# A small matrix product's share of a sum, moved from TensorE to VectorE (attention layer and mixture of experts on 8 cores)

## The chip, the cores and the metric

The kernel runs on one Trainium2 chip, on 8 cores, each with 2 of the 16 sequences of the batch. No core speaks with another. The time is that of the slowest core in device microseconds; lower is better. A core has five engines: TensorE (PE, with its weight loads PEld), VectorE (DVE), ScalarE (ACT), GpSimd (POOL) and SyncE (SP, which here only issues DMA transfers). Each runs its own list of instructions in order, and they wait for each other by semaphores.

## The reference, cut to what matters

The layer is a pre-norm attention (16 heads of 8, LoRA weights) followed by a mixture of 8 experts, of which each token takes the best two. The second half, per token `n`:

```python
xf = layernorm(x1).reshape(b * t, c)                       # c = 128, 2 x 512 tokens a core
probs = softmax(xf @ gate_w + gate_b)                      # 8 experts
gates, expert_idx = top_k(probs, 2)
h = relu(einsum('nc,ech->neh', xf, w1) + b1)               # h = 256
expert_out = einsum('neh,ehc->nec', h, w2) + b2            # b2: (8, 128)
weights = einsum('nk,nke->ne', gates, one_hot(expert_idx, 8))
out = x1 + einsum('ne,nec->nc', weights, expert_out)
```

So b2 enters as `sum over e of weights[n, e] * b2[e, :]`, for every token.

## The kernel before, in words

**Tiling.** A batch `b` (0 or 1 on each core) has 512 tokens: 128 partitions times `QT` = 4 tiles of tokens. `X1[b]`, `acc[b]` (the same memory as `x_in[b]`) and `xn[b]` hold token rows, 128 x 4 x 128 values. `weight[b]` has the gate's weights, 128 x 4 x 8, zero where an expert is not among the two. PSUM has 8 banks of 128 x 512.

**Stages.** The slots `t` = 0 to 39 (`SLOTS`) are the attention of both batches; the gate of batch 0 and the hidden layers of its experts 0 and 1 are made in slots 36 to 38. Then a loop over `n` from 2 to 17 makes the experts' part: expert number `n` runs from 0 to 15, 0 to 7 for batch 0 and 8 to 15 for batch 1. In turn `n` of that loop
- PE makes `hidden(n)` (6 products, L723 to L725), then perhaps a small product of the table `SMALL_AFTER_HIDDEN`, then `expert_out(n - 2)` (16 products, L834), then perhaps a small product of the table `SMALL_AFTER_OUT`;
- ACT applies ReLU to the two halves of the hidden layer (L976);
- DVE adds the output of expert `n - 2`, times the weight, to the rows of its batch (`add_expert`, L1104: four scalar_tensor_tensor of 128 x 128, one for each tile of tokens).

The outputs have three banks in turn (`Y_RING`), so `expert_out(n)` waits until expert `n - 3` is added.

**Small products.** They go through one shared bank, `SMALL_BANK`, one after the other. `small_filled` counts those that PE has written and `small_emptied` those that an engine has read; `fill(name)` makes PE wait until the one before is read. In the experts' part the attention of batch 1 is still to be finished in this way: "ctx1_0" after `hidden(2)` and "ctx1_1" after `expert_out(0)` turn the context (L597) and DVE reads them in `scale_ctx(1, 0)` and `scale_ctx(1, 1)` (a reciprocal, L1035, and a product into `full`, L1036); "attn1" and "out1" are the output projection, which `add_out(1)` adds to `X1[1]`; DVE norms the sum (`token_scales`, `normalise`, L989 to L1018); "x2_1" turns it (L550), ACT copies it, and `split_x(1)` splits it into a rounded part and a rest (L1049, L1051), which `hidden(8)` waits for. "gate1" is the gate of batch 1.

**b2.** The DRAM array `b2` is 32 x 512, laid out so that one product of the turned weights `wT[b]` (32 x 128) with it gives the b2 sum of all four token tiles. PE turns `weight[b]` ("wT0", "wT1", L611), ACT copies it into `wT[b]` (`copy_weights_turned`, L865), PE makes the product ("b2_0", "b2_1", L616, two passes of 128 x 512), and DVE adds the bank to `acc[b]` (`add_b2`, L1113): for batch 0 in turn 8, for batch 1 in turn 13. The array is loaded at the start of SP's queue (L371, 64 KB).

**The order on DVE around the change.** In slot 38 `early_relu(1)` and `gate_weights(0)`. In turn 2 `scale_ctx(1, 0)`, `add_expert(0)`, `scale_ctx(1, 1)`. In turn 4 `add_expert(2)`, `add_out(1)`, `token_scales`, `normalise`. In turn 7 `split_x(1)`, `gate_logits(1)`, `add_expert(5)`. In turn 8 `add_b2(0)`, `gate_weights(1)`, `add_expert(6)`. In turn 13 `add_b2(1)`. `link` is a wait for the instruction before it on the same engine.

Of the kernel before, what the change touches and what calls it, by code (L numbers as in the profile page):

```python
# [28 lines left out]
P = 128  # L29
# [7 lines left out]
E = 8  # L37
# [44 lines left out]
PROBS_RING = 3  # L82
W1_BEHIND, W2_BEHIND = (1, 2), (3, 4, 5, 6)

# [20 lines left out]
SMALL_AFTER_HIDDEN = {2: "ctx1_0", 7: "gate1"}  # L105
SMALL_AFTER_OUT = {2: "ctx1_1", 3: "attn1", 4: "out1", 5: "wT0", 6: "x2_1", 7: "b2_0", 10: "wT1", 12: "b2_1"}
SMALL_IN_DRAIN = [n for t in range(STEPS, SLOTS) for n in small_in_slot(t)]
# [63 lines left out]
def layer(nc, d, out):  # L171
    with ExitStack() as ctx:
# [3 lines left out]
        def sem(name):  # L176
            return ctx.enter_context(nc.semaphore(name))
# [57 lines left out]
        b1 = sb("b1", [P, E * FC])  # L235
        b2 = sb("b2", [QT * E, S])
        wT = [sb(f"wT{b}", [QT * E, P]) for b in range(B)]
        gate_w = sb("gate_w", [P, E])
# [18 lines left out]
        x_loaded = [sem(f"x{b}_loaded") for b in range(B)]  # L257
        w1_in, w2_in, gate_in, b_in = sem("w1_in"), sem("w2_in"), sem("gate_in"), sem("b_in")
        small_filled, small_emptied = sem("small_filled"), sem("small_emptied")
        cleared = sem("cleared")  # L260
# [97 lines left out]
        def _(sp):  # L358
# [11 lines left out]
            sp.dma_start(b1[:, :], d["b1T"]).then_inc(b_in, 16)  # L370
            sp.dma_start(b2[:, :], d["b2"]).then_inc(b_in, 16)  # L371

            place_group(sp, 1)

            for k in range(STEPS // QT):
# [7 lines left out]
                if k + 2 < GROUPS:  # L383
                    place_group(sp, k + 2)
                if k in W1_BEHIND:
                    e = slice(W1_BEHIND.index(k) * E // len(W1_BEHIND), (W1_BEHIND.index(k) + 1) * E // len(W1_BEHIND))
                    sp.dma_start(w1[:, e, :], d["w1"][e].rearrange("e c h -> c e h")).then_inc(w1_in, 16)
# [130 lines left out]
        def _(pe):  # L518
# [46 lines left out]
            def pass_small(name):  # L565
                kind, _, rest = name.partition("_")
                b = int(name[-1]) if kind in ("x2", "b2") else int(kind[-1])
                small = small_of(name)
# [36 lines left out]
                elif kind == "x2":  # L605
                    fill(name)
                    last = turn(small, xn[b], normalised, QT * (b + 1))
                elif kind.startswith("wT"):
                    fill(name)
                    pe.wait_ge(weight_ready, b + 1)  # L610
                    last = pe.transpose(small[0:QT * E, 0:P], weight[b][:, :, :].rearrange("p q e -> p (q e)"), ident[:, :])  # L611
                elif kind == "b2":

                    fill(name)
                    pe.wait_ge(b_in, 16 * 2)
                    last = pe.matmul(small, wT[b][:, :], b2[:, :], start=True, stop=True)  # L616
                else:
                    fill(name)
                    pe.wait_ge(gate_in, 16 * 2)
                    last = tokens_times(small, xnT[b], gate_w[:, :], E)  # L620
# [228 lines left out]
        def _(act):  # L849
# [12 lines left out]

            def copy_weights_turned(b):
                act.wait_ge(small_filled, small_before(f"wT{b}") + 1)
                act.activation(wT[b][:, :], small_of(f"wT{b}")[0:QT * E, 0:P], ACT.Copy).then_inc(small_emptied, 1)  # L865

            def first_lo_rows(part):
# [92 lines left out]

            act.wait_ge(b_in, 16 * 2)
            for n in range(Y_LAG, EXPERTS):
                if n == 4:
                    copy_small("attn1", attnT)
                if n == 6:
                    copy_weights_turned(0)
                if n == 7:
                    copy_small("x2_1", xnT[1][:, :])
                if n == 11:
                    copy_weights_turned(1)  # L970
                for m in range(FC * n, FC * (n + 1)):
# [10 lines left out]
        def _(dve):  # L982
# [70 lines left out]
            def early_relu(n):  # L1053
                for m in range(FC * n, FC * (n + 1)):
                    dve.wait_ge(hidden_ready, m + 1)
                    dve.wait_ge(b_in, 16 * 2)
                    dve.tensor_scalar(h(m), hidden_bank(m), chunk_bias(m), 0.0, ALU.add, ALU.max).then_inc(early_h_ready, 1)
# [50 lines left out]

            def add_b2(b, n):

                dve.wait_ge(small_filled, small_before(f"b2_{b}") + 1)
                dve.wait_ge(y_added, n + 1)
                dve.tensor_tensor(acc[b][:, :, :], small_of(f"b2_{b}").rearrange("p (q c) -> p q c", q=QT), acc[b][:, :, :], ALU.add)\  # L1113
                   .then_inc(small_emptied, 1)
                dve.wait_ge(small_emptied, small_before(f"b2_{b}") + 1)

# [31 lines left out]
            for t in range(SLOTS):  # L1148
# [18 lines left out]
                if t == 38:  # L1167
                    gate_weights(0)

            for n in range(Y_LAG, EXPERTS + Y_LAG):  # L1170
# [5 lines left out]
                if n == 8:  # L1176
                    add_b2(0, n - Y_LAG - 1)
                    gate_weights(1)
                if n == 13:
                    add_b2(1, n - Y_LAG - 1)  # L1180
                add_expert(n - Y_LAG)
                if n == 2:
                    scale_ctx(1, 1)
# [82 lines left out]
```

## Time and profile before

| | us |
|---|---|
| runs of the kernel before | 173.34, 174.4, 189.76 (median 174.4) |
| the profiled execution's own time | 171.76 |
| its span, slowest core (the others 167.8 and up) | 169.7 |
| busy in it: PE | 161.8 |
| DVE | 125.3 |
| ACT | 107.1 |
| POOL | 34.3 |

The profile is of one execution, on its slowest core (core 6). The span goes from the first instruction to the last; the time has 2.1 us more around it. "Busy" is the time in which an engine had an instruction in work. `L834` is line 834 of the kernel. A row of a timeline is a run of like instructions: its start, its length from the first start to the last end, and in brackets how long the engine was idle before it and who ended that. Matmuls overlap each other, so the step from one start to the next says more of PE's pace than a duration does. Windows give the granted clock of TensorE as a share of the full one (1.00 is 2.4 GHz, 0.50 is 1.2 GHz).

### The profile page before, as it was taken

Reading aid. Unit: us, or ns where it says so; the run is one execution under the profiler, and the core shown is the slowest. Engines: PE = TensorE matmul, PEld = TensorE weight load, DVE = VectorE, ACT = ScalarE, POOL = GpSimd, SP = SyncE. Lnnn points to the kernel's source line nnn. Section 1 sums busy time; section 2 is a strip of 40 time slices with the busy share of each in tenths; the row PEclk is TensorE's granted clock in tenths of the full one; section 3 lists DMA queues with packets and bytes.
Section 4 is the critical chain, followed back from the end, with each engine's and each line's share of the span. In section 5 each row is a group of like instructions: output and inputs, shape, how many; then the busy total and the mean of one; then the engine's idle time right before and its main releaser. Section 6 shows DMA issues by size and latency. Waiting matters only on the chain.

```text
span 169.7 us, 3375 instructions; the slowest of 8 cores (167.8 to 169.7 us)
## 1 busy us (share of the span) xinstructions
PE 161.8 (95%) x1280; PEld 95.5 (56%) x1280; DVE 125.3 (74%) x274; ACT 107.1 (63%) x206; POOL 34.3 (20%) x53
## 2 busy tenths in 40 slices
PE   6799999999998999899998999999999999999993
PEld 2343545433443344334453335569999888997892
DVE  1886999999998999999899923385288594233534
ACT  3241757999999899996969997443434434533420
POOL 8714447766101941010000100000000000000000
PEclk9978999999999999999999999999999999999999
DMA  4450113404233221403120000000000000100001
GB/s 119 115 119 2 45 47 70 155 18 118 93 95 125 74 86 49 113 19 98 45 68 4 6 0 4 0 0 0 6 0 0 0 4 0 62 0 4 0 0 62
DMA packets 8242, 7.75 MB, mean 46 GB/s; under 512 B 1793, under 2 KB 6337, under 8 KB 8162
## 3 DMA queue, kind: packets, MB, share of 16 engines
q1 hardware_dynamic: 7744, 6.54, 13.6%
q0 software_dynamic: 192, 0.92, 2.1%
q8 instruction: 10, 0.16, 0.4%
q10 hardware_dynamic: 290, 0.07, 0.2%
q14 instruction: 6, 0.05, 0.1%
HBM read 4.12 MB, written 0.52 MB: 27 GB/s over the span
## 4 chain that ended last, share of the span: by engine, by line
PE 84%; DVE 8%; ACT 3%; DMA 2%; issue 1%; DVEq 0%
PE PS L700 18%; PE PS L679 16%; PE PS L834 16%; PE PS L723 5%; PE PS L725 4%; PE PS L724 4%; PE PS L664 4%; DVE rowmax L1028 3%; PE PS L653 3%; PE PS L730 2%; DMA x_in<-in_x 2%; PE PS L555 2%; PE PS L633 2%; ACT probs L904 2%; PE PS L550 1%; PE PS L561 1%
## 5 line engine op out<-in xcount | busy, mean ns | idle before, releaser
L1028 DVE TENSOR_REDUCE rowmax<-PS 128x2 f32<-128x1024 f32 x64 | 74.1, 1219 | 2.9 <-PE PS L664 2.4
L904 ACT ACTIVATE probs<-PS 128x512 f32<-128x512 f32 x128 | 67.8, 595 | 6.4 <-PE PS L679 5.4
L700 PE MATMUL PS<-probs,V 128*32 128x256 f32 x512 | 40.7, 391 | 1.7 <-ACT full L919 1.7
L679 PE MATMUL PS<-Qst,Kst 32*128 32x512 f32 x128 | 36.9, 495 | 0.2 <-DVE full L1036 0.2
L976 ACT ACTIVATE probs<-PS,b 128x512 f32<-128x512 f32 x28 | 19.2, 688 | 21.9 <-PE PS L725 21.5
L664 PE MATMUL PS<-Kst,Qst 32*128 32x512 f32 x128 | 32.0, 494 | 0.0
L1104 DVE SCALAR_TENSOR_TENSOR x_in<-PS,weight,x_in 128x128 f32<-128x128 f32 x56 | 15.8, 344 | 19.5 <-PE PS L834 19.4
L679 PEld LDWEIGHTS PS<-Qst,Kst 32*128 32x128 f32 x128 | 16.1, 181 | 23.5 <-issue 13.3
L834 PEld LDWEIGHTS PS<-w,probs 128*128 128x128 f32 x224 | 26.8, 192 | 1.0
L834 PE MATMUL PS<-w,probs 128*128 128x128 f32 x224 | 27.0, 275 | 0.0
L700 PEld LDWEIGHTS PS<-probs,V 128*32 128x32 f32 x512 | 10.3, 108 | 17.7 <-ACT probs L904 13.4
L664 PEld LDWEIGHTS PS<-Kst,Qst 32*128 32x128 f32 x128 | 12.0, 181 | 4.4 <-issue 3.1
L723 PE MATMUL PS<-whole_hi,w_hi 128*128 128x512 f32 x32 | 14.0, 439 | 0.0
L492 POOL TENSOR_TENSOR nm_lo<-nm_whole,nm_hi 16x128 fp32r<-16x128 f32 x8 | 3.6, 447 | 50.2 <-ACT nm_hi L895 50.2
L725 PE MATMUL PS<-whole_hi,w_lo 128*128 128x512 f32 x32 | 12.7, 397 | 0.0
L724 PE MATMUL PS<-whole_lo,w_hi 128*128 128x512 f32 x32 | 12.7, 395 | 0.0
L730 PE MATMUL PS<-warmer 128*128 128x512 bf16 x27 | 9.2, 459 | 1.7 <-DVE warmer L984 1.4
L723 PEld LDWEIGHTS PS<-whole_hi,w_hi 128*128 128x128 f32 x32 | 6.0, 189 | 3.5 <-issue 2.3
L725 PEld LDWEIGHTS PS<-whole_hi,w_lo 128*128 128x128 f32 x32 | 6.0, 188 | 1.4
L724 PEld LDWEIGHTS PS<-whole_lo,w_hi 128*128 128x128 f32 x32 | 6.1, 190 | 0.7
L446 POOL TENSOR_TENSOR whole_lo<-full,whole_hi 128x512 fp32r<-128x512 f32 x4 | 5.1, 1272 | 4.8 <-ACT whole_hi L882 4.7
L861 ACT ACTIVATE xnT<-PS 128x512 f32<-128x512 f32 x4 | 2.4, 598 | 5.5 <-PE PS L550 5.5
(115 smaller groups left out, 142.0 us busy)
## 6 DMA issues: line engine op xcount, KB each, us to landing
w<-in_w SPq DMA_DIRECT2D x2, 512.0 KB, 4.5
w<-in_w SPq DMA_DIRECT2D x4, 256.0 KB, 3.1
Kst<-whole_hi SPq DMA_DIRECT2D x14, 64.0 KB, 2.1
Qst<-whole_hi SPq DMA_DIRECT2D x14, 64.0 KB, 2.1
x_in<-in_x SPq DMA_DIRECT2D x2, 256.0 KB, 5.4
Kst<-whole_lo SPq DMA_DIRECT2D x7, 64.0 KB, 2.1
Qst<-whole_lo SPq DMA_DIRECT2D x7, 64.0 KB, 2.2
WT<-in_WT SPq DMA_DIRECT2D x1, 256.0 KB, 6.6
```

Of the source, the lines that this page charges most:

```text
L664: pe.matmul(PS[:, j, :], Qst[b][rows, g, q * P:(q + 1) * P], Kst[b][rows, g, :], start=True, stop=True)\
L679: pe.matmul(st_bank(J * w + i), Kst[b][rows, g, q * P:(q + 1) * P], Qst[b][rows, g, :], start=True, stop=True).then_inc(st_ready, 1)
L700: last = pe.matmul(ctx_bank[32 * j:32 * j + 32, queries], values[:, at:at + 32], probs[:, w % PROBS_RING, j, queries], start=first, stop=l ...
L723: pe.matmul(bank, w1_hi[:, e, cols], x_hi[b], start=True, stop=False)
L724: pe.matmul(bank, w1_hi[:, e, cols], x_lo[b], start=False, stop=False)
L725: pe.matmul(bank, w1_lo[:, e, cols], x_hi[b], start=False, stop=True).then_inc(hidden_ready, 1)
L730: pe.matmul(PS[:, bank, :], warmer[:, 0:P], warmer[:, :], start=True, stop=True)
L834: last = pe.matmul(bank[:, q * C:(q + 1) * C], h(FC * n + c)[:, q * P:(q + 1) * P], w2[:, FC * e + c, :], start=c == 0, stop=c == FC - 1)
L904: act.activation(probs[:, w % PROBS_RING, B_HEADS[i], :], st_bank(n), ACT.Exp)\
L976: act.activation(h(m), hidden_bank(m), ACT.Relu, bias=chunk_bias(m)).then_inc(h_ready, 1)
L1028: dve.reduce_max(rowmax[k % 2][:, 2 * p:2 * p + 2, q], PS[:, 2 * p:2 * p + 2, :], AX_X).then_inc(max_taken, 1)
L1104: last = dve.scalar_tensor_tensor(out=acc[b][:, q, :], in0=PS[:, bank, q * C:(q + 1) * C], scalar=weight[b][:, q, e:e + 1], in1=before[:, ...
```

## The change

The b2 sum is no longer a product on PE. The array `b2` goes to every partition (`b2_all`, 128 x 8 x 128 values, 512 KB written), by a broadcasting DMA that SP issues behind the last piece of the maxima (`k` = 7). A new `add_share(b, e, to)` does on DVE what one expert's b2 adds: four scalar_tensor_tensor of 128 x 128, rows of `b2_all` times the token's weight plus the rows of `to`, and a wait for the last. There are 16 shares. Four of batch 0 (`SHARES_AHEAD`) go into `X1[0]` right behind `gate_weights(0)` in slot 38 (`shares_of_x1`). The other twelve stand in `SHARES_AFTER`, by turn, behind the turn's `add_expert`: for batch 0 one in turn 3, one in turn 5 and two in turn 6, for batch 1 two in turn 9 and one each in turns 10 to 15. The small products "wT0", "wT1", "b2_0", "b2_1", ACT's two copies and DVE's two `add_b2` are gone, and the early load of `b2` too.

```diff
-W1_BEHIND, W2_BEHIND = (1, 2), (3, 4, 5, 6)
+W1_BEHIND, W2_BEHIND, B2_BEHIND = (1, 2), (3, 4, 5, 6), 7
...
-SMALL_AFTER_OUT = {2: "ctx1_1", 3: "attn1", 4: "out1", 5: "wT0", 6: "x2_1", 7: "b2_0", 10: "wT1", 12: "b2_1"}
+SMALL_AFTER_OUT = {2: "ctx1_1", 3: "attn1", 4: "out1", 6: "x2_1"}
+
+
+SHARES_AHEAD = 4
+SHARES_AFTER = {3: [(0, 4)], 5: [(0, 5)], 6: [(0, 6), (0, 7)], 9: [(1, 0), (1, 1)], 10: [(1, 2)], 11: [(1, 3)], 12: [(1, 4)],
+                13: [(1, 5)], 14: [(1, 6)], 15: [(1, 7)]}
...
-        b2 = sb("b2", [QT * E, S])
-        wT = [sb(f"wT{b}", [QT * E, P]) for b in range(B)]
+        b2_all = sb("b2_all", [P, E, C])
...
-            sp.dma_start(b2[:, :], d["b2"]).then_inc(b_in, 16)
...
+                if k == B2_BEHIND:
+                    sp.dma_start(b2_all[:, :, :].rearrange("p e c -> p (e c)"), d["b2"].broadcast_to([P, E * C])).then_inc(b2_in, 16)
...
-                elif kind.startswith("wT"):
-                    fill(name)
-                    pe.wait_ge(weight_ready, b + 1)
-                    last = pe.transpose(small[0:QT * E, 0:P], weight[b][:, :, :].rearrange("p q e -> p (q e)"), ident[:, :])
-                elif kind == "b2":
-
-                    fill(name)
-                    pe.wait_ge(b_in, 16 * 2)
-                    last = pe.matmul(small, wT[b][:, :], b2[:, :], start=True, stop=True)
...
-                if n == 6:
-                    copy_weights_turned(0)
...
-                if n == 11:
-                    copy_weights_turned(1)
...
-            def add_b2(b, n):
-
-                dve.wait_ge(small_filled, small_before(f"b2_{b}") + 1)
-                dve.wait_ge(y_added, n + 1)
-                dve.tensor_tensor(acc[b][:, :, :], small_of(f"b2_{b}").rearrange("p (q c) -> p q c", q=QT), acc[b][:, :, :], ALU.add)\
-                   .then_inc(small_emptied, 1)
-                dve.wait_ge(small_emptied, small_before(f"b2_{b}") + 1)
+            def add_share(b, e, to):
+
+                for q in range(QT):
+                    last = dve.scalar_tensor_tensor(out=to[:, q, :], in0=b2_all[:, e, :], scalar=weight[b][:, q, e:e + 1],
+                                                    in1=to[:, q, :], op0=ALU.mult, op1=ALU.add)
+                link(last)
+
+            def shares_of_x1(b):
+
+                dve.wait_ge(b2_in, 16)
+                dve.wait_ge(weight_ready, b + 1)
+                for e in range(SHARES_AHEAD):
+                    add_share(b, e, X1[b])
...
                 if t == 38:
                     gate_weights(0)
+                    shares_of_x1(0)
...
                 if n == 8:
-                    add_b2(0, n - Y_LAG - 1)
                     gate_weights(1)
-                if n == 13:
-                    add_b2(1, n - Y_LAG - 1)
                 add_expert(n - Y_LAG)
+                for b, e in SHARES_AFTER.get(n, ()):
+                    dve.wait_ge(weight_ready, b + 1)
+                    dve.wait_ge(y_added, n - Y_LAG + 1)
+                    add_share(b, e, X1[b] if n - Y_LAG < E * b else acc[b])
```

The waits on `b_in` fall from 32 to 16 everywhere, as only `b1` counts there now.

## Rows read from the trace of the kernel before

**Rows 1.** Spans of the cores and mean granted TensorE clock.

```profile
core 1: 169.0 us, clock 0.990
...
core 5: 169.5 us, clock 0.990
core 6: 169.7 us, clock 0.990
```

**Rows 2.** The page: busy shares of the engines, and the chain by engine.

```profile
PE 161.8 (95%) x1280; PEld 95.5 (56%) x1280; DVE 125.3 (74%) x274; ACT 107.1 (63%) x206; POOL 34.3 (20%) x53
...
PE 84%; DVE 8%; ACT 3%; DMA 2%; issue 1%; DVEq 0%
```

**Rows 3.** What PE waited for, whole span: in total, times, longest.

```profile
PE PS L700 <- ACT full L919: 1.7, 3, 0.6
...
PE PS L550 <- DVE xn L1018: 1.2, 1, 1.2
```

**Rows 4.** Timeline of PE, 133 to 154 us: start, length, engine, line, operation.

```profile
133.18 2.03 PE L834 MATMUL PS<-w,probs 128*128 128x128 f32 x16
...
136.19 0.50 PE L723 MATMUL PS<-whole_hi,w_hi 128*128 128x512 f32 x1
...
142.58 0.48 PE L723 MATMUL PS<-whole_hi,w_hi 128*128 128x512 f32 x1
...
145.88 0.48 PE L723 MATMUL PS<-whole_hi,w_hi 128*128 128x512 f32 x1
...
147.36 1.95 PE L834 MATMUL PS<-w,probs 128*128 128x128 f32 x16
149.07 0.48 PE L723 MATMUL PS<-whole_hi,w_hi 128*128 128x512 f32 x1
...
153.47 0.50 PE L723 MATMUL PS<-whole_hi,w_hi 128*128 128x512 f32 x1
```

**Rows 5.** Timeline, all engines, 114 to 116 us, around "ctx1_0" and "ctx1_1".

```profile
114.41 0.19 DVE L1087 SCALAR_TENSOR_TENSOR weight<-rank,gates 128x32 f32<-128x32 f32 x1
114.52 0.35 DVE L1035 RECIPROCAL inv<-PS 128x32 f32<-128x32 f32 x1
114.90 0.42 DVE L1036 TENSOR_TENSOR full<-PS,inv 128x256 f32<-128x256 f32 x1
...
115.90 0.60 PE L597 MATMUL PS<-ident,full 128*128 128x128 f32 x4
```

**Rows 6.** Timeline of DVE, 123 to 133 us (brackets: idle before, its end).

```profile
123.36 1.12 DVE L1104 SCALAR_TENSOR_TENSOR x_in<-PS,weight,x_in 128x128 f32<-128x128 f32 x4 [2.50 <-PE PS L834]
...
125.11 0.87 DVE L989 BATCH_NORM_STATS2 stats<-X 128x6 f32<-128x128 f32 x4
...
128.22 1.12 DVE L1018 TENSOR_SCALAR xn<-X,mv,nr 128x128 f32<-128x128 f32 x4
129.25 1.12 DVE L1104 SCALAR_TENSOR_TENSOR x_in<-PS,weight,x_in 128x128 f32<-128x128 f32 x4
...
131.79 0.43 DVE L1049 CAST whole_hi<-xnT 128x512 fp32r<-128x512 f32 x1
132.26 0.69 DVE L1051 TENSOR_TENSOR whole_lo<-xnT,whole_hi 128x512 fp32r<-128x512 f32 x1
```

**Rows 7.** The page's groups: busy, mean ns of one, of `add_expert`.

```profile
L1104 DVE SCALAR_TENSOR_TENSOR x_in<-PS,weight,x_in 128x128 f32<-128x128 f32 x56 | 15.8, 344 | 19.5 <-PE PS L834 19.4
```

**Rows 8.** Timeline, all engines, at 78 us: a DVE end that frees PE.

```profile
77.52 0.42 DVE L1036 TENSOR_TENSOR full<-PS,inv 128x256 f32<-128x256 f32 x1
...
78.00 0.58 PE L679 MATMUL PS<-Qst,Kst 32*128 32x512 f32 x2
```

**Rows 9.** Timeline of SP's DMA issues: the last piece of the maxima.

```profile
96.14 0.52 SPq L381 DMA_DIRECT2D Qst<-nm_lo  x1
```

**Rows 10.** DMA issues: KB each, and us to landing.

```profile
w<-in_w SPq DMA_DIRECT2D x2, 512.0 KB, 4.5
```

**Rows 11.** Stretch 11 to 12 us: busy times, granted clock, DMA share, GB/s.

```profile
11.00:12.00 1.00, 1.00 (x4) 0.35 (x2) 0.70 (x6) 0.76 (x1) 0.07 (x1) 0.50 0.00 0
```

More of the change, by code:

```diff
@@ L258, in layer @@
         w1_in, w2_in, gate_in, b_in = sem("w1_in"), sem("w2_in"), sem("gate_in"), sem("b_in")
+        b2_in = sem("b2_in")
         small_filled, small_emptied = sem("small_filled"), sem("small_emptied")
@@ L566, in pass_small @@
                 kind, _, rest = name.partition("_")
-                b = int(name[-1]) if kind in ("x2", "b2") else int(kind[-1])
+                b = int(name[-1]) if kind == "x2" else int(kind[-1])
                 small = small_of(name)
@@ L861, in copy_small @@
                 act.activation(to, small_of(name), ACT.Copy).then_inc(small_emptied, 1)
-            def copy_weights_turned(b):
-                act.wait_ge(small_filled, small_before(f"wT{b}") + 1)
-                act.activation(wT[b][:, :], small_of(f"wT{b}")[0:QT * E, 0:P], ACT.Copy).then_inc(small_emptied, 1)
             def first_lo_rows(part):
@@ L959, in _ @@
                     exp_logits(0)
-            act.wait_ge(b_in, 16 * 2)
+            act.wait_ge(b_in, 16)
             for n in range(Y_LAG, EXPERTS):
@@ L1055, in early_relu @@
                     dve.wait_ge(hidden_ready, m + 1)
-                    dve.wait_ge(b_in, 16 * 2)
+                    dve.wait_ge(b_in, 16)
                     dve.tensor_scalar(h(m), hidden_bank(m), chunk_bias(m), 0.0, ALU.add, ALU.max).then_inc(early_h_ready, 1)
@@ L1246 @@
     arrays["w2"] = ffn("w2")
-    per_token_tile = np.zeros((QT, E, QT, C), ffn("b2").dtype)
-    for q in range(QT):
-        per_token_tile[q, :, q, :] = ffn("b2")
-    arrays["b2"] = per_token_tile.reshape(QT * E, S)
+    arrays["b2"] = ffn("b2").reshape(1, E * C)
     for name in ("ident", "slopes", "consts"):
```

## The prediction

> **What bounds the kernel now.** I read five views. First the spans and clocks of the cores: they lie close together, and the slowest are those whose mean clock is 0.990 [rows 1]. Then the page's shares: PE (TensorE) is busy for 95% of the span and DVE (VectorE) for 74%, and 84% of the chain that ended last is PE, 8% DVE [rows 2]. Then what PE waited for: over the whole span the longest entries are 1.7 us in three waits and one of 1.2, none of them in the experts' part [rows 3]. So from the first expert to the last the path is PE's instruction stream itself, in the order in which it is written, and an edit is worth what it takes out of that stream or what wait it puts into it.
>
> The fourth view is PE's timeline in the experts' part [rows 4]. One expert (six hidden matmuls, sixteen output matmuls) has a period of 149.07 - 145.88 = 3.19 us. DVE has one task per expert there, the four instructions of `add_expert`, 1.12 us. On average DVE has about 2 us free in each period, and that is where the change means to put its work. The question is whether it is free at the places where the shares are put. The fifth view, DVE's timeline around 112 to 116 us and 124 to 136 us, says no: in these two stretches DVE has hardly a gap [rows 5, 6].
>
> **What is removed.** On PE, two transposes of the weights and two b2 products.
> - Transpose: a period with one is 145.88 - 142.58 = 3.30 us, without 3.19 [rows 4]. 0.11 us each, 0.22 together.
> - The second product: the period with it is 153.47 - 149.07 = 4.40 us, 1.21 more than 3.19 [rows 4]. The first: from the start of expert 5's output to the next hidden product 136.19 - 133.18 = 3.01 us, against 149.07 - 147.36 = 1.71 without it, so 1.30 [rows 4].
> - Together 0.22 + 1.21 + 1.30 = 2.73 us of PE's stream. All of it is on the path.
>
> The two copies on ScalarE and the two `add_b2` on DVE go too. PE's stream covers both (nothing of PE waits for these engines there), so they count nothing.
>
> **What is added: the price of a share.** A share is four scalar_tensor_tensor of 128x128 with every operand in SBUF, and then a wait for the last. That form is not in the trace. The nearest rows are the four of `add_expert` (one operand in PSUM) and the four tensor_scalar of `normalise` (SBUF to SBUF with per-partition scalars): 1.12 us for four in both [rows 6]. To it comes the chain's wait: in `scale_ctx` the second instruction of a chain starts at 114.90, the first ends at 114.52 + 0.35 = 114.87, so 0.03 to 0.05 with the rounding [rows 5]. I take 1.12 + 0.05 = 1.17 us. Bounds: below, four bn_stats of the same 128x128 in 0.87 us, so with the wait about 0.91 a share [rows 6]; above, no overlap of neighbours at all, four times the mean 0.344 us of `add_expert`'s [rows 7] and the wait, so 1.41. The value is that of the two rows whose form is closest. Sixteen shares are 18.7 us of DVE.
>
> The rule that speaks for a lower price: the Trainium skill, VectorE: DVE Perf Modes, section on the TRN2 errata, gives 58 + elements cycles for SBUF to SBUF and 120 + elements for PSUM to SBUF, which at 0.96 GHz is an estimated 0.19 against 0.26 us for 128 elements. The trace agrees with 0.26 for the PSUM form, but shows 0.26 for `normalise`, which reads SBUF; by the page a share would be 0.82 us and the sum 3.07 - 7 x 0.35 = about 0.6 us.
>
> **First place: `shares_of_x1(0)`, right behind `gate_weights(0)`.** In the program's order DVE's next task after the weights is `scale_ctx(1, 0)`; today it starts at 114.52 and ends at 115.32. PE has finished expert 0's output and starts the transposes of "ctx1_1" at 115.90; these need the same bank, so PE waits in `fill` for `scale_ctx(1, 0)` to have read it [rows 5]. The slack is 115.90 - 115.32 less the 0.06 us from a DVE end to PE's start (77.52 + 0.42 = 77.94 to 78.00 [rows 8]), 0.52 us. Now four shares stand ahead of it. They begin at 114.64, when the weights are written (114.41 + 0.19, and 0.04), and take 4 x 1.17 = 4.68; `scale_ctx` starts at 119.32 and ends at 120.12, and PE goes on at 120.18. **PE stands still for 4.28 us.** Queued behind "ctx1_1" on PE are hidden product 3, expert 1's output and the whole rest: the order is fixed, nothing can pass. Since PE had no idle time later in which to catch up, the whole amount stays.
>
> **Shares 4 to 7 of the first batch, and `split_x(1)`.** All times here are in the old frame, that is without the 4.28 us. Share (0, 4) behind expert 1 is free: DVE idles there for 2.5 us before 123.36 [rows 6]. Then comes `add_out(1)` and the norm of the second batch, which ends at 128.22 + 1.12 = 129.34 and in which DVE falls behind: expert 3 is added at 129.25 with no idle time ahead of it. Now share (0, 5) follows it, 130.41 to 131.58; expert 4 is added till 132.70; shares (0, 6) and (0, 7) run to 135.08; and only then `split_x(1)`, which today starts at 131.79 and takes 1.16 us till 132.95 (132.26 + 0.69) [rows 6]. It ends at 136.24, and hidden product 8, the first of the second batch, can start at 136.30. Without the transpose and the b2 product PE would like to start it at 133.18 - 0.11 + 1.71 = 134.78. **A second stop of 1.52 us.** What would be late next is the second batch's gate (`gate_logits(1)`, ScalarE's exponential, `gate_weights(1)`): it holds back only `add_expert`, and PE needs an addition only three experts later, because the outputs have three banks.
>
> **Shares of the second batch.** Behind experts 7 to 13, 1.12 + 1.17 = 2.29 us in a period of 3.19; only behind expert 7 are there two (3.46 us), and the next period takes the rest up. Experts 14 and 15 have none, so the last additions and the last store stand as they do. Cost 0; if that cover were gone it would be 1.17 us each.
>
> **The DMA.** b2 is now 512 KB spread over the partitions, on SP's queue behind the last pieces of the maxima (the last issued at 96.14 [rows 9]), so at about 96.7. A load of 512 KB lands in 4.5 us [rows 10], so it is there at about 101.2, 13 us before its first use. Nothing but the stores stands behind it on SP. The pieces ahead of it are ahead in the queue as well, and the 256 KB load that stood behind such pieces has made PE wait for nothing. The early 64 KB load that goes away was not waited for. Cost 0 for both.
>
> **Sum by work and waits**: 4.28 + 1.52 - 2.73 = **+3.07 us**. By the low price of a share (0.26 less, four and three shares on the path) 1.04 and 0.78 less: +1.25. By the high price (0.24 more) +4.75.
>
> **TensorE's clock.** It comes on top. In this trace the granted clock of core 6 falls to half (the 1.2 GHz level) at 11 us [rows 11], in the kernel's first part. Ahead of it PE had small products with pauses between them; the longest on this core, for the first batch's norm, is 1.2 us [rows 3]. Three cores (1, 5, 6) have a mean clock of 0.990 [rows 1]: 1% of 169.7 us is 1.7 us of lost clock, or about 3.4 us at half. So pauses much lighter than 4.28 us were followed by a fall on three cores of eight. Once PE resumes in a stretch that it bounds itself, 3.4 us at half clock cost 1.7 us. I take one such stretch, 1.7; bounds 0 (it holds) and 3.4 (one behind each stop, on the slowest core). The Trainium skill, TensorE: Matmul & The Clock Gate, section on the clock gate, says that the throttled state is the default and that activity releases it. That speaks against this change; the dip in [rows 11] agrees.
>
> So 3.07 + 1.7 = +4.8 us. The profiled execution's own time is 171.76 us (span 169.7), which gives **176.5** for one like it. Two of the three runs shown are 173.34 and 174.4, 1.6 and 2.6 us above the profiled one, so I put 2.0 on it: **178.5 us**.
>
> **Rivals and chances.** About 2% (3.5 us) is what a measurement of this kernel can tell from no change.
> - A, both stops and one low stretch, +4.8: chance 0.50. A2, a low stretch behind the second stop as well, +6.5, 180.2 us: 0.17. For it: the slowest of eight cores counts, and a pause of 1.2 us was followed by a fall on core 6. Against: the second stop is short, and the work around it is dense.
> - B, the clock holds through both stops, +3.07, 176.8 us, within 2%: 0.16. For it: only three of the eight cores show the dip at the start. Against: 4.28 us is far longer than any of those.
> - D, a share costs 0.91 us or less because it reads no PSUM: +1.25, 175.0 us, or 176.7 with a low stretch. Within 2%. Against: `normalise` reads no PSUM either and has 1.12. 0.12.
> - E, the other side: the shares cost PE nothing and the removed 2.73 us is pure gain, 171.76 + 2.0 - 2.73 = 171.0 us. It decides where DVE's four shares fit into the slack of 0.52 us ahead of "ctx1_1", 0.13 us a share, or where PE isn't at that wait yet. For it: DVE's mean load of 74%. Against: every row there. 0.05.
>
> Faster by over 2%: 0.02 (E alone gives only 1.6%); within 2%: 0.31 (B, D and most of E); slower: 0.67 (A, A2). The range goes from D without a clock loss, 175.0, to 182.0, near A2 with the high price of a share (171.76 + 2.0 + 4.75 + 3.4 = 181.9).
>
> **What the new profile would show.** PE idle for about 4.3 us ahead of "ctx1_1" with DVE's `full` (L1036) as releaser, and for 1.5 us ahead of hidden product 8 with `whole_lo` as releaser; four shares of 1.12 us each and 0.04 between them; periods of 3.19 us with no step of 4.40; a granted clock of half behind the first stop. I am wrong if a share takes well under 1 us, if one of the stops is missing, if the clock stays whole on the slowest core, or if the second batch's shares make PE wait.

## The result and the profile after

The changed kernel takes 178.69 us in the median of four runs (178.25 to 179.0), the kernel before 174.03 us on the same chip. The ratio is 1.030, 95% interval 1.026 to 1.034: it is **slower by 3%**, about 5 us. The ratio leaves out slow executions, such as the one of 189.76 us of the kernel before.

| | before | after |
|---|---|---|
| the profiled execution's own time, us | 171.76 | 178.55 |
| span of the slowest core, us | 169.7 (core 6) | 176.7 (core 0) |
| busy: PE / DVE, us | 161.8 / 125.3 | 162.4 / 142.0 |

The page of the changed kernel, engines' busy shares and the chain by engine, against [rows 2]:

```profile
PE 162.4 (92%) x1272; PEld 96.6 (55%) x1274; DVE 142.0 (80%) x336; ACT 106.7 (60%) x204; POOL 34.3 (19%) x53
...
PE 69%; DVE 19%; issue 3%; DMA 3%; ACT 3%; SPq 0%; DVEq 0%
```

DVE's part of the chain has risen from 8 to 19%: the path now leaves PE for DVE at several places. PE's busy time did not fall, although eight of its instructions are gone. What PE waited for says where (in all, times, longest), against [rows 3]:

```profile
PE PS L603 <- DVE full L1025: 4.2, 1, 4.2
...
PE PS L720 <- DVE whole_lo L1040: 1.4, 1, 1.4
...
PE PS L676 <- DMA Qst<-nm_lo: 0.4, 1, 0.4
```

Three waits that the kernel before does not have. The first is "ctx1_1" waiting for `scale_ctx(1, 0)`, the second hidden product 8 waiting for `split_x(1)`. On all eight cores they are 4.2 and 1.4 us. The third, for the last piece of the maxima (`nm_lo`), was not forecast: 0.3 to 0.4 us on every core, ahead of the experts' part.

DVE around the first stop (timeline, core 0):

```profile
116.12 0.19 DVE L1076 SCALAR_TENSOR_TENSOR weight<-rank,gates 128x32 f32<-128x32 f32 x1
116.43 4.67 DVE L1101 SCALAR_TENSOR_TENSOR X<-b_all,weight,X 128x128 f32<-128x128 f32 x16
121.13 0.36 DVE L1024 RECIPROCAL inv<-PS 128x32 f32<-128x32 f32 x1
121.52 0.42 DVE L1025 TENSOR_TENSOR full<-PS,inv 128x256 f32<-128x256 f32 x1
```

Four shares are one row, 16 instructions in 4.67 us, and the next task starts 121.13 - 116.43 = 4.70 us after they did: 1.175 us a share, against 1.17 in the forecast.

PE at the same place, and where the later stages begin (timeline, core 0), against [rows 4, 5]:

```profile
115.82 1.95 PE L831 MATMUL PS<-w 128*128 128x128 f32 x16
122.00 1.12 PE L603 MATMUL PS<-ident,full 128*128 128x128 f32 x4 [4.23 <-DVE full L1025]
...
125.18 1.95 PE L831 MATMUL PS<-w 128*128 128x128 f32 x16
...
139.69 0.95 PE L561 MATMUL PS<-gate_w,xnT 128*128 128x8 f32 x8
...
143.93 0.50 PE L720 MATMUL PS<-whole_hi,w_hi 128*128 128x512 f32 x1 [1.40 <-DVE whole_lo L1040]
...
167.74 5.52 PE L831 MATMUL PS<-w,probs 128*128 128x128 f32 x48
```

The same places in the kernel before that [rows 4, 5] do not show (timeline, core 6):

```profile
114.11 1.95 PE L834 MATMUL PS<-w 128*128 128x128 f32 x16
...
117.74 1.95 PE L834 MATMUL PS<-w 128*128 128x128 f32 x16
...
132.37 0.95 PE L555 MATMUL PS<-gate_w,xnT 128*128 128x8 f32 x8
...
161.35 5.52 PE L834 MATMUL PS<-w,probs 128*128 128x128 f32 x48
```

From these starts comes a ledger of the experts' part. In its first line, for instance, 122.00 - 115.82 = 6.18 stands against 115.90 - 114.11 = 1.79.

| stretch of PE's stream | before | after | difference |
|---|---|---|---|
| output of expert 0 to "ctx1_1" | 1.79 | 6.18 | +4.39 |
| "ctx1_1" to output of expert 1 | 1.84 | 3.18 | +1.34 |
| to "gate1" | 14.63 | 14.51 | -0.12 |
| "gate1" to hidden product 8 | 3.82 | 4.24 | +0.42 |
| to the last three outputs (48 products in one row) | 25.16 | 23.81 | -1.35 |
| these to the end of the span | 8.35 | 8.96 | +0.61 |
| sum | 55.59 | 60.88 | +5.29 |

The two spans differ by 176.7 - 169.7 = 7.0 us; the other 1.71 us lie ahead of the ledger, where expert 0's output begins at 115.82 instead of 114.11 us.

The second line is the clock. "ctx1_1" and the six hidden products behind it take 3.18 us instead of 1.84. The granted clock of cores 0 and 1 around it (windows; the third number from the right is the granted clock):

```profile
120.00:122.00 2.00, 0.00 (x0) 0.00 (x1) 1.93 (x7) 0.00 (x0) 0.00 (x0) 0.85 0.00 0
122.00:124.00 2.00, 2.00 (x7) 1.81 (x8) 1.76 (x6) 0.00 (x0) 0.00 (x0) 0.50 0.00 0
124.00:126.00 2.00, 2.00 (x12) 1.73 (x12) 0.00 (x0) 1.31 (x2) 0.00 (x0) 0.79 0.00 0
```

```profile
118.00:120.00 2.00, 1.16 (x5) 1.17 (x6) 1.79 (x7) 0.00 (x0) 0.00 (x0) 0.50 0.00 0
120.00:122.00 2.00, 2.00 (x6) 1.51 (x6) 0.77 (x2) 0.69 (x1) 0.00 (x0) 0.50 0.00 0
122.00:124.00 2.00, 2.00 (x10) 1.90 (x9) 0.00 (x0) 0.69 (x1) 0.00 (x0) 0.50 0.03 8
```

On core 0 PE fell to 1.2 GHz while it stood still and came back about 2.8 us after it had resumed. On core 1 (the second fence) it was still at half level when the products of expert 1 ran. Every one of the eight cores fell behind the first stop, none behind the second. The loss, taken as what the two stretches from "ctx1_1" to "gate1" have above the 1.84 and 14.51 us of a whole clock, is 1.34 us on core 0 and 2.58 on core 7, 2.0 in the mean.

The end of the ledger, +0.61, is DVE's (timeline of core 0):

```profile
169.78 1.13 DVE L1093 SCALAR_TENSOR_TENSOR x_in<-PS,weight,x_in 128x128 f32<-128x128 f32 x4 [0.81 <-DVE x_in L1101]
171.01 1.14 DVE L1101 SCALAR_TENSOR_TENSOR x_in<-b_all,weight,x_in 128x128 f32<-128x128 f32 x4
172.19 2.36 DVE L1093 SCALAR_TENSOR_TENSOR x_in<-PS,weight,x_in 128x128 f32<-128x128 f32 x8
```

Share (1,7) at 171.01 stands between the addition of expert 13 and that of 14. The last row shows experts 14 and 15 added with no idle time ahead of them: PE's outputs were there already.

### The profile page after: what moved, and what is told of

Its sections match the earlier page's. It is cut to its first block, busy times and chain, and to the rows that moved or that the text cites. A ratio compares the mean times of both kernels' runs of the same rounds, so it can differ in the third digit from the quotient of the medians.

```text
span 176.7 us, 3429 instructions; the slowest of 8 cores (174.0 to 176.7 us)
## 1 busy us (share of the span) xinstructions
PE 162.4 (92%) x1272; PEld 96.6 (55%) x1274; DVE 142.0 (80%) x336; ACT 106.7 (60%) x204; POOL 34.3 (19%) x53
## 4 chain that ended last, share of the span: by engine, by line
PE 69%; DVE 19%; issue 3%; DMA 3%; ACT 3%; SPq 0%; DVEq 0%
PE PS L697 16%; PE PS L676 15%; PE PS L831 10%; PE PS L720 4%; PE PS L661 4%; PE PS L721 3%; PE PS L722 3%; DVE rowmax L1017 3%; DVE x_in L1093 3%; PE PS L650 3%; DVE X L1101 2%; DVE x_in L1101 2%; DMA x_in<-in_x 2%; PE PS L630 2%; PE PS L727 2%
## 5 line engine op out<-in xcount | busy, mean ns | idle before, releaser
L965 ACT ACTIVATE probs<-PS,b 128x512 f32<-128x512 f32 x28 | 19.2, 688 | 26.4 <-PE PS L722 26.0
L720 PE MATMUL PS<-whole_hi,w_hi 128*128 128x512 f32 x32 | 14.6, 455 | 1.4 <-DVE whole_lo L1040 1.4
L1101 DVE SCALAR_TENSOR_TENSOR x_in<-b_all,weight,x_in 128x128 f32<-128x128 f32 x40 | 11.4, 347 | 1.0
L1101 DVE SCALAR_TENSOR_TENSOR X<-b_all,weight,X 128x128 f32<-128x128 f32 x24 | 6.8, 348 | 0.4
L603 PE MATMUL PS<-ident,full 128*128 128x128 f32 x16 | 3.0, 320 | 4.2 <-DVE full L1025 4.2
```

What stands on the lines that cost most here:

```text
L720: pe.matmul(bank, w1_hi[:, e, cols], x_hi[b], start=True, stop=False)
L965: act.activation(h(m), hidden_bank(m), ACT.Relu, bias=chunk_bias(m)).then_inc(h_ready, 1)
L1101: last = dve.scalar_tensor_tensor(out=to[:, q, :], in0=b2_all[:, e, :], scalar=weight[b][:, q, e:e + 1], in1=to[:, q, :], op0=ALU.mult, op ...
```

## The experiments

The ratios are to the kernel before on the same chip, with 95% intervals. Where a difference is under 1% the rows decide, since apart from what the clock does the stretches of the ledger repeat within 0.05 us on all cores of a kernel, the last one within 0.2 (`e9_pool` is the exception).

The changed kernel itself was run again beside them (`e0_change`) and has a ratio of 1.024 (1.017 to 1.030) there, against 1.030 in the result, so two ratios from different chips can't be told apart at half a per cent. A steadier measure is the mean of the eight cores' spans instead of the slowest one. Over the runs that the ratios take, in us (the differences are of the unrounded means):

| kernel | mean span | the kernel before on that chip | difference |
|---|---|---|---|
| `e0_change` | 175.1 | 168.9 | +6.2 |
| `e5_early_dma` | 174.9 | 168.9 | +6.0 |
| `e1_ahead_late` | 168.7 | 168.5 | +0.2 |
| `e2_warm` | 172.9 | 168.5 | +4.4 |
| `e3_split_first` | 173.3 | 168.5 | +4.8 |
| `e4_last_early` | 174.5 | 168.5 | +6.0 |
| `e7_delay_only` | 175.1 | 168.5 | +6.6 |
| `e8_no_b2` | 166.6 | 168.5 | -2.0 |
| `e6_spread` | 167.6 | 168.9 | -1.3 |
| `e10_fitted` | 166.2 | 168.5 | -2.4 |
| `e9_pool` | 171.0 | 168.9 | +2.1 |

### The first stop

`e1_ahead_late` moves the four early shares and nothing else.

```diff
-SHARES_AHEAD = 4
+SHARES_AHEAD = 0
-SHARES_AFTER = {3: [(0, 4)], 5: [(0, 5)], 6: [(0, 6), (0, 7)], 9: ...
+SHARES_AFTER = {3: [(0, 4)], 5: [(0, 5)], 6: [(0, 6), (0, 7)], 8: [(0, 0), (0, 1), (0, 2), (0, 3)], 9: ...
```

> The changed kernel with its four early shares (0,0) to (0,3) moved from slot 38 to turn 8, behind the addition of expert 6; all else as it is. Theory (the four early shares make PE wait before ctx1_1, and the wait lets the clock fall): no wait of PE for L1025 there, no stretch of half clock behind it; 4.4 us of wait and 1.3 to 2.5 us of clock gone, so 5.7 to 6.9 us less than the changed kernel, about 172 to 173 us. The wait before hidden product 8 stays at about 1.4 us. Rival 1 (the clock falls for another cause, such as the small products themselves): only 4.4 us less, about 174.3. Rival 2 (DVE is the bound of the whole part, the shares cost wherever they stand): PE waits elsewhere, at the three output banks, and the time stays above 177.

Measured: 172.89 us, ratio 1.003 (0.999 to 1.008). From the output of expert 0 to "ctx1_1" it is 1.79 us again, from there to expert 1's output 1.84, to "gate1" 14.51; no core shows a low clock there. PE on core 4 (timeline):

```profile
115.11 1.95 PE L831 MATMUL PS<-w 128*128 128x128 f32 x16
116.90 0.60 PE L603 MATMUL PS<-ident,full 128*128 128x128 f32 x4
```

Against the change's 1.030 that is 2.7%, about 4.7 us, less than the 5.7 to 6.9 expected and by the slowest core's time alone nearer to rival 1. But the rows show 4.39 us of stop and the whole loss of the clock gone, and the mean span is 6.2 - 0.2 = 6.0 us lower, so rival 1 is out. Why the slowest core gains less than the mean one is taken up at the end. The 18.7 us of DVE work are not in themselves what makes the kernel slow; most of the loss is four shares at one place.

`e7_delay_only` is the other way round: the kernel before, with nothing removed, and 16 such instructions in front of `scale_ctx(1, 0)`. Its tile is cleared once in slot 32.

```diff
                 if t == 38:
                     gate_weights(0)
+                    dve.wait_ge(weight_ready, 1)
+                    for e in range(4):
+                        for q in range(QT):
+                            last = dve.scalar_tensor_tensor(out=spare[:, q, :], in0=ident[:, :], scalar=weight[0][:, q, e:e + 1],
+                                                            in1=spare[:, q, :], op0=ALU.mult, op1=ALU.add)
+                        link(last)
```

> The kernel before with nothing removed, and with sixteen scalar_tensor_tensor of 128x128 (four groups with a wait behind each, into a tile that nothing reads) on DVE behind gate_weights(0), where the changed kernel has its four early shares. Theory (the first stop and the clock behind it are the work of these four shares alone): PE waits 4.2 us for scale_ctx before ctx1_1, the granted clock is half behind it on every core, and the time is 4.4 + 1.3 to 2.6 us = 5.7 to 7.0 us above the kernel before, ratio 1.033 to 1.040. Rival (the stop is hidden in the kernel before by other work and only the removal of the b2 products bares it): ratio under 1.01.

Measured: 179.82 us, ratio 1.042 (1.036 to 1.048), a little above the expected 1.033 to 1.040, which its interval overlaps. What PE waited for on core 0:

```profile
PE PS L598 <- DVE full L1037: 4.1, 1, 4.1
```

The stretch to "ctx1_1" is 6.09 us, 4.30 more than before. Behind it 1.4 to 2.6 us are lost at half clock, again on all eight cores. The delay alone gives the stop and the fall, and it raises the mean span by 6.6 us.

### What the clock costs

`e2_warm` lets PE work on nothing during the stop.

```diff
                 expert_out(n - Y_LAG)
+                if n == 2:
+                    keep_warm(19, 3)
                 if n in SMALL_AFTER_OUT:
```

> The changed kernel with 19 bf16 products of 128x512 into an unused bank on PE, between the output of expert 0 and ctx1_1, where PE now stands still; they take about 19 x 0.21 = 4.0 of the 4.4 us and their result is not used. Theory (the clock's fall behind the stop is a cost of its own, 1.3 to 2.5 us a core): the stop of the useful stream stays at about 4.4 us, the granted clock stays whole behind it, and the time falls by 1.3 to 2.5 us, to about 176.2 to 177.4. Rival (PE at half clock is hidden behind DVE, the fall costs nothing): same as the changed kernel within 0.4 us.

Measured: 175.79 us, ratio 1.021 (1.015 to 1.027), where the change has 1.030 (1.026 to 1.034) and 1.024 in its second measurement. By the ratios the gain is not shown, so it rests on the rows and on the mean span, which is 6.2 - 4.4 = 1.8 us lower. The time lies just under the expected 176.2 to 177.4, which was reckoned from another chip. PE on core 1, timeline and one window:

```profile
114.00 1.95 PE L831 MATMUL PS<-w 128*128 128x128 f32 x16
115.79 4.26 PE L727 MATMUL PS<-warmer 128*128 128x512 bf16 x19
120.18 0.66 PE L603 MATMUL PS<-ident,full 128*128 128x128 f32 x4
```

```profile
120.00:122.00 2.00, 1.88 (x11) 1.60 (x11) 1.84 (x7) 0.43 (x1) 0.00 (x0) 1.00 0.04 8
```

The useful stream stands just as long (120.18 - 114.00 = 6.18 us), and the granted clock stays 1.00. From "ctx1_1" to expert 1's output it is 1.89 us on every core, and 14.51 to "gate1", where the changed kernel has up to 3.48 and 15.46. The stretches behind it are the same in both kernels, so nothing hid the loss: of the stop's price about 2 us were the clock, and the rival (half clock hidden behind DVE) is out.

### The second stop

`e3_split_first` moves three shares behind `split_x(1)`.

```diff
-SHARES_AFTER = {3: [(0, 4)], 5: [(0, 5)], 6: [(0, 6), (0, 7)], 9: ...
+SHARES_AFTER = {3: [(0, 4)], 8: [(0, 5), (0, 6), (0, 7)], 9: ...
```

> The changed kernel with shares (0,5), (0,6) and (0,7) moved from turns 5 and 6 to turn 8, behind the split of x2_1. Theory (second stop, 3 shares x 1.17 us on the chain that ends in split_x(1)): the wait of PE for whole_lo before hidden product 8 is gone, 1.4 to 1.7 us less, about 177.1. The first stop stays at 4.2 us. Rival (PE would wait there for something else, the norm chain itself, since the removed b2 product had covered it): less than 0.5 us is gained.

Measured: 176.43 us, ratio 1.025 (1.019 to 1.031), too near 1.030 for a verdict by time. By the rows it is clear (PE, core 4):

```profile
138.32 0.95 PE L561 MATMUL PS<-gate_w,xnT 128*128 128x8 f32 x8
139.13 2.03 PE L831 MATMUL PS<-w,probs 128*128 128x128 f32 x16
140.91 0.48 PE L720 MATMUL PS<-whole_hi,w_hi 128*128 128x512 f32 x1
```

140.91 - 138.32 = 2.59 us (2.60 on core 0) against 4.24, and no wait for `whole_lo`. The second stop costs 4.24 - 2.60 = 1.64 us; the mean span is 6.2 - 4.8 = 1.4 us lower.

### The end

`e4_last_early` moves one share.

```diff
-SHARES_AFTER = {..., 12: [(1, 4)], 13: [(1, 5)], 14: [(1, 6)], 15: [(1, 7)]}
+SHARES_AFTER = {..., 12: [(1, 4), (1, 7)], 13: [(1, 5)], 14: [(1, 6)]}
```

> The changed kernel with the last share (1,7) moved from turn 15 to turn 12, which then has two. Theory (behind expert 13 PE makes outputs at 1.79 us each, DVE needs 1.13 + 1.17 + 1.13 us for two additions and the share, so it is late at the end): the last additions end 0.65 us earlier against PE's last output, 0.65 us less. Rival (the last half-output of expert 15 sets the end anyway): less than 0.2 us.

Measured: 177.66 us, ratio 1.034 (1.030 to 1.037); by time nothing is gained against 1.030. In its profiled execution the clock's loss behind the first stop is 1.6 to 2.8 us a core, which differs from run to run by more than is looked for here. The end itself is as expected (DVE, core 0):

```profile
167.89 1.13 DVE L1093 SCALAR_TENSOR_TENSOR x_in<-PS,weight,x_in 128x128 f32<-128x128 f32 x4 [0.82 <-DVE x_in L1101]
169.62 2.40 DVE L1093 SCALAR_TENSOR_TENSOR x_in<-PS,weight,x_in 128x128 f32<-128x128 f32 x8 [0.60 <-PE PS L831]
```

DVE waits for PE again ahead of the last two experts, and from the last row of outputs to the end it is 8.30 to 8.42 us on all cores, 0.6 less than the 8.96 to 9.04 of the change. A gain of 0.6 us is shown by the rows alone; neither the time nor the mean span, which scatter by the clock's fall, show it.

### The third wait

SP's issues of the last two pieces of the maxima, kernel after, core 0, against [rows 9]:

```profile
96.86 0.53 SPq L385 DMA_DIRECT2D Qst<-nm_hi  x1
97.82 0.53 SPq L385 DMA_DIRECT2D Qst<-nm_lo  x1
98.40 0.43 SPq L390 DMA_DIRECT2D b_all<-in_b  x1
```

The second comes 0.96 us behind the first, where the seven pairs before them are 0.6 to 0.7 apart, and the load of b2 is issued only after both. `e0_change` is the changed kernel again, as a yardstick, and `e5_early_dma` gives SP one more small DMA at the place where the load of b2 was.

```diff
             sp.dma_start(b1[:, :], d["b1T"]).then_inc(b_in, 16)
+            sp.dma_start(spare[:, 0:E * FC], d["b1T"]).then_inc(spare_in, 16)
```

> The changed kernel as it is, a yardstick on the same chip as the three kernels beside it. By the times so far about 1.030 of the kernel before (1.025 to 1.034); PE idle 4.2 us before ctx1_1 and 1.4 before hidden product 8 on every core, half clock behind the first stop on every core and behind the second on none.

> The changed kernel with one more small DMA (8 KB, a second copy of b1 into a tile that nothing reads) at the place on SP's queue where the load of b2 was before, so that every later DMA of SP has the position in its instruction list that it had in the kernel before. Theory (the 0.3 to 0.4 us that PE waits for the last nm_lo is a pause in SP's own issue, 0.96 instead of 0.60 us between the last nm_hi and nm_lo, that moved with SP's instruction list): the pause moves away from that pair and the wait of PE is gone; 0.4 us less. Rival (the 512 KB load of b2_all takes the DMA engines from nm_lo): the wait stays at 0.3 to 0.4 us, since that load is still there.

Measured: ratio 1.024 (1.017 to 1.030) and 1.027 (1.020 to 1.033), no difference by time. By the rows: `e0_change` has the wait for `nm_lo` and the step of 0.96 us, `e5_early_dma` has neither, though the load of 512 KB follows at the same place (core 3):

```profile
94.86 0.54 SPq L388 DMA_DIRECT2D Qst<-nm_hi  x1
95.46 0.52 SPq L388 DMA_DIRECT2D Qst<-nm_lo  x1
96.03 0.46 SPq L393 DMA_DIRECT2D b_all<-in_b  x1
```

The other kernels divide in the same way: the step is 0.94 to 0.96 us in those without a small DMA at that place (`e3_split_first`, `e8_no_b2`) and 0.59 to 0.60 us in those with one (the kernel before, `e6_spread`, `e9_pool`, `e10_fitted`). So it is not the transfer that delays `nm_lo`, but a pause of about 0.36 us in SP's own issue, which falls on this pair when one DMA is missing ahead of it. Where the pause falls otherwise, and what SP does in it, is not shown.

### The removal alone

`e8_no_b2` has no share at all; b2's part of the result is missing.

```diff
-SHARES_AHEAD = 4
-SHARES_AFTER = {3: [(0, 4)], ...
+SHARES_AHEAD = 0
+SHARES_AFTER = {}
...
-                    shares_of_x1(0)
```

> The changed kernel without any share: the b2 sum is left out of the result, everything else stands, so it is the removal alone. Theory: 2.73 us of PE's stream less than the kernel before, partly given back by the 0.35 us wait for the last nm_lo, which stays: 2.4 us less, ratio 0.986; the PE timeline from expert 0 to the last output is 2.7 us shorter. Rival (the products' place is taken by waits for ScalarE or DVE): less than 1 us is gained.

Measured: 170.77 us, ratio 0.988 (0.982 to 0.993). The ledger's stretches are 14.51, 2.60 and 23.79 us where the kernel before has 14.63, 3.82 and 25.16: 0.12 + 1.22 + 1.37 = 2.71 us of PE's stream, and the 0.4 us wait for `nm_lo` is there. The gain aimed at is real, though under the 2% that a single comparison tells apart: the interval excludes 1, and the mean span is 2.0 us lower.

### Shares where DVE has time

`e6_spread` (in turns 2, 3, 7, 8 and from 9 on) and `e10_fitted`, the second try. Both have the small DMA of `e5_early_dma`. In both a share of turn 2 stands behind `scale_ctx(1, 1)`; `e10_fitted` has one more ahead of the addition of expert 0, behind `scale_ctx(1, 0)`, where PE does not wait for it. The core of `e10_fitted`:

```diff
-SHARES_AHEAD = 4
+SHARES_AHEAD = 0
+SHARES_BEFORE = {2: [(0, 0)], 7: [(0, 5)]}
+SHARES_AFTER = {2: [(0, 1)], 3: [(0, 2), (0, 3)], 5: [(0, 4)], 8: [(0, 6), (0, 7)], 9: [(1, 0)], 10: [(1, 1), (1, 2)],
+                11: [(1, 3)], 12: [(1, 4)], 13: [(1, 5), (1, 6)], 14: [(1, 7)]}
...
+                for b, e in SHARES_BEFORE.get(n, ()):
+                    dve.wait_ge(weight_ready, b + 1)
...
+                    add_share(b, e, X1[b] if n == Y_LAG else acc[b])
                 add_expert(n - Y_LAG)
```

> The changed kernel with all shares where DVE has time (one in turn 2 behind scale_ctx(1,1), two in turn 3, one in 7, four in 8; for batch 1 one each in 9, 10, 11 and 14, two each in 12 and 13), with the early small DMA of e5. Theory (the loss is only in places, and PE's 2.73 us are real): no stop before ctx1_1, none before hidden product 8, last additions as before, no clock loss behind them; 2.7 us less than the kernel before, ratio about 0.984. Rival (DVE's 18.7 us cost wherever they are, by delay at the three banks or at the end): ratio 1.00 or above.

> All 16 shares placed by DVE's free time, more tightly than in e6: (0,0) before the addition of expert 0 and (0,1) behind scale_ctx(1,1) in turn 2, two in turn 3, one in 5, one before the addition in turn 7, two in 8, then one each in turns 9, 11, 12, 14 and two each in 10 and 13; the early small DMA of e5. Theory (e6 lost 1.6 us at the end, 9.95 instead of 8.35 us from PE's last outputs to the end, because DVE was still behind): no stop, the end back at 8.4 us, 2.7 us less than the kernel before, ratio 0.984 or a little less, and below e6's by about 0.009 as both stand against the kernel before. Rival (DVE has a fixed price of about 0.1 us at each change between additions and shares, so that it is late at the end in any order): the end stays at 9 us or more.

Measured: `e6_spread` 171.68 us, ratio 0.985 (0.980 to 0.990); `e10_fitted` 169.84 us, ratio 0.983 (0.978 to 0.989). Both beat the kernel before by less than 2%, but with intervals clear of 1 and a mean span lower by 1.3 and 2.4 us. Neither has a stop or a low clock on any core from expert 0's output to PE's last one. The end of each on core 3 (DVE), `e6_spread` first:

```profile
160.06 1.14 DVE L1105 SCALAR_TENSOR_TENSOR x_in<-b_all,weight,x_in 128x128 f32<-128x128 f32 x4
161.24 3.59 DVE L1097 SCALAR_TENSOR_TENSOR x_in<-PS,weight,x_in 128x128 f32<-128x128 f32 x12
```

```profile
159.50 1.13 DVE L1098 SCALAR_TENSOR_TENSOR x_in<-PS,weight,x_in 128x128 f32<-128x128 f32 x4 [0.42 <-DVE x_in L1106]
161.23 2.39 DVE L1098 SCALAR_TENSOR_TENSOR x_in<-PS,weight,x_in 128x128 f32<-128x128 f32 x8 [0.60 <-PE PS L836]
```

In `e6_spread` the last three experts are added back to back, 12 instructions in a row, 9.94 to 10.03 us from PE's last row of outputs to the end. In `e10_fitted` DVE waits for PE and the end is 8.36 to 8.44, as before the change (8.31 to 8.49). The expected step of 0.009 between the two ratios isn't shown, as their intervals overlap almost wholly; in the mean spans it is 1.1 us. That `e6_spread` would end as before was wrong: it puts four shares into turn 8 (4.66 us in a row) and two each into turns 12 and 13, and an addition with its shares takes 2.41 us (one share) or 3.59 (two) instead of the 2.29 and 3.46 that I had counted, so DVE was still behind at the end.

### The sum on GpSimd

`e9_pool` gives GpSimd the sum of batch 0 and of five experts of batch 1.

```diff
+                for e in range(experts):
+                    to = b2_sum[b] if e == 0 else b2_part
+                    link(pool.tensor_tensor(to[:, :, :], b2_all[:, e, :].unsqueeze(1).to_broadcast([P, QT, C]),
+                                            weight[b][:, :, e:e + 1].to_broadcast([P, QT, C]), ALU.mult))
+                    if e:
+                        link(pool.tensor_tensor(b2_sum[b][:, :, :], b2_sum[b][:, :, :], b2_part[:, :, :], ALU.add))
```

> The b2 sum of batch 0 and of five experts of batch 1 made on GpSimd as products and sums of 128x512 into a tile of its own, the other three shares on DVE in turns 9 to 11, and one addition of 128x512 on DVE per batch (turns 8 and 13); the early small DMA of e5. GpSimd is idle there. Theory: 29 instructions... of about 1.27 us (row of whole_lo, 1272 ns) hidden on GpSimd, PE's 2.73 us gained: ratio about 0.984, like the version with spread shares. Rival (GpSimd and DVE disturb each other where both read SBUF): DVE's additions take longer than 1.13 us for four while GpSimd runs, and if DVE's chain of the norm is stretched by over 1.8 us PE waits before hidden product 8; ratio 0.99 or more.

Measured: 175.87 us, ratio 1.010 (1.005 to 1.014); GpSimd has 24 instructions, not 29 as the expectation says. The rival held, though at another place than `add_expert`. DVE in the norm of batch 1 and GpSimd beside it, core 3:

```profile
125.63 1.13 DVE L1012 TENSOR_TENSOR nr<-nr 128x4 f32<-128x4 f32 x1
126.79 0.16 DVE L1013 SCALAR_TENSOR_TENSOR nr<-nr 128x4 f32<-128x4 f32 x1
126.99 0.90 DVE L1014 SCALAR_TENSOR_TENSOR nr<-nr 128x4 f32<-128x4 f32 x1
127.92 0.16 DVE L1015 TENSOR_TENSOR nr<-nr 128x4 f32<-128x4 f32 x1
```

```profile
125.44 1.29 POOL L519 TENSOR_TENSOR b_sum<-b_sum,b_part 128x512 f32<-128x512 f32 x1
126.81 1.06 POOL L516 TENSOR_TENSOR b_part<-b_all,weight 128x512 f32<-128x512 f32 x1
```

Instructions on four elements take 1.13 and 0.90 us instead of 0.16, and end within 0.05 us of GpSimd's. The norm ends late, and PE waits 2.8 us for `xn` before "x2_1". This stop costs clock too: on seven of the eight cores, all but core 3, the granted clock is at half behind it (core 0, windows):

```profile
132.00:134.00 2.00, 2.00 (x9) 1.48 (x9) 1.90 (x8) 0.85 (x2) 0.00 (x0) 0.80 0.00 0
134.00:136.00 2.00, 2.00 (x10) 1.81 (x8) 1.75 (x5) 1.12 (x2) 0.00 (x0) 0.50 0.00 0
```

From expert 1's output to "gate1" it is 17.92 us on core 3 and 18.6 to 19.2 on the others, instead of 14.51.

## Why the prediction was right, and where it was not

The forecast of 178.5 us and "slower" held, and so did the mechanism, two stops of PE and a fall of the clock behind the first; the time is 178.69. That the two numbers are so close is luck in part: two terms put at nothing were not nothing, one was too small, and something outside of the sum cancelled them. By its steps:

- **Removed, 2.73 us.** `e8_no_b2` shows 2.71.
- **Price of a share, 1.17 us.** 1.175. An instruction with every operand in SBUF has a mean of 347 ns, the one with an operand in PSUM 344; rival D is out.
- **First stop, 4.28 us.** 4.39 in the step of PE's starts, and it goes with the four shares (`e1_ahead_late`, `e7_delay_only`).
- **Second stop, 1.52 us.** 1.64 (`e3_split_first`).
- **Clock, 1.7 us.** The fall came where forecast, on eight cores of eight, and not behind the second stop, so A and not A2. The term was too small: 1.3 to 2.6 us a core, 2.0 in the mean. I had taken the length of the dip at the start, but how much of a low stretch lies behind the stop and not in it differs from core to core. The argument from core 6, that a pause of 1.2 us was followed by a fall, was weak: in the kernel before cores 1 and 5 fell at the start too, with no wait of PE over 0.3 us between its first product and the fall. (The list of waits also has 1.4 us ahead of PE's first product, which the forecast passes over.)
- **"Experts 14 and 15 have none, so the last additions and the last store stand as they do."** This step failed: 0.6 us (`e4_last_early`). I costed every share by a period of 3.19 us. Behind expert 13 PE has no hidden products left and gives an output each 1.79 us, so DVE, which needs 1.13 + 0.10 + 1.18 + 1.13 us there, is late.
- **"The DMA ... Cost 0 for both."** Failed too: 0.3 to 0.4 us. The transfers do nothing, as said. What I left out is that taking one DMA out of SP's list shifts a pause of SP's issue to another place.
- **From the profiled execution to the median, +2.0 us.** The base that it gives, 171.76 + 2.0 = 173.76, fits the 174.03 measured. But in measured sizes the terms are 4.39 + 1.64 - 2.71 + 2.0 + 0.6 + 0.35 = 6.3 us for a mean core, 1.5 more than the +4.8 of the forecast, and the mean span does rise by 6.2 us. The metric is the slowest core, and in the same runs of `e0_change` and the kernel before its span rises by only 176.2 - 171.8 = 4.4 us. In the kernel before the slowest core stands 171.8 - 168.9 = 2.9 us above the mean one: in those runs its mean granted clock is 0.97 or 0.98 and that of most others 0.99 or 1.00. In the changed kernel every core has 0.97 to 0.99, and the slowest stands 1.1 us above the mean. This difference between the slowest and the mean core is not in the forecast, and it took back about what the sum lacked. Why a core that loses clock elsewhere does not lose it on top in the changed kernel is not shown.

The two profiled executions differ by more, 178.55 - 171.76 = 6.8 us. Their slowest cores differ by the ledger's 5.29 us, in which the clock is 1.34, and by 1.71 ahead of it: 0.3 to 0.4 for `nm_lo`, and 1.4 at the start, where core 0 of the changed kernel has 6.8 us at half clock in its first 16 us and core 6 before has 3.4.

## What to carry to other kernels

Look at where the receiving engine is free, not at how much it is free: the same 16 shares cost 3% with eight of them at bad places, and gain 1.7% with all at good ones. A task put in front of one that frees a shared buffer costs its length less the slack there (4.7 us of shares, 4.2 us of standstill), and if the stop is long the clock's fall on top of it; where such a stop can't be avoided, idle products on TensorE kept the clock. When the metric is the slowest of eight cores, look at the mean core too: here the loss was 6.2 us on the mean core and 4.4 on the slowest. And cost the last turns of a pipelined loop by their own pace, not by the period.

## What the runs showed of the hardware that I had not expected

- A pause of 4.2 us in PE took the clock to half on eight cores of eight, in each of five kernels with that pause and no filler; one of 2.8 us (`e9_pool`) on seven of eight; one of 1.4 us, in dense work, on none. The Trainium skill, TensorE: Matmul & The Clock Gate, section on the clock gate, has the throttled state as the default and activity as what lifts it; the runs agree, and `e2_warm` shows that products without use count as activity.
- GpSimd stops DVE for whole instructions: 0.16 us become 0.90 to 1.13 us in `e9_pool`, while `add_expert`, with one operand in PSUM, keeps its mean of 343 ns. The Trainium skill, SBUF — State Buffer, section "SBUF: two separate sides", says that a DVE instruction with two SBUF inputs and a GpSimd instruction that reads SBUF exclude each other for the whole of an instruction. The ends of both engines' instructions within 0.05 us of each other agree.
- A pause of 0.36 us in SP's issue falls on one pair of DMAs or not, as one small DMA more or less stands ahead of it in SP's list (`e0_change`, `e5_early_dma`).
